# Shared down product by token halves, logits in four matmuls, and a chunk opened behind the output product

## The diff under test

Shared down product: hf gets two buffers by pair, and one step multiplies all six slices for one half (128 tokens) of a pair, opening its half of PO itself; the zero product that opened the whole bank goes. VectorE adds one chunk's shared output a step, behind yg. Logits: the high half of x1 is multiplied with both halves of gw in one matmul (36 columns), the low half with the high half of gw, so four matmuls; VectorE adds the two column groups. Opening of a chunk: its transposes, G and differences are issued behind the output product of the chunk before, ahead of that step's late fillers, and ScalarE copies its tokens there too. VectorE's dt and softplus work and u_lo move back within the step.

```diff
--- before.py
+++ after.py
@@ -150,12 +150,6 @@
         eng.wait_ge(sem, count)
 
 
-def until(eng, sem, count):
-
-    if count > 0:
-        eng.wait_ge(sem, count)
-
-
 def mamba(nc, kept, uT, u, w_in, conv_w, conv_b, dt_bias, a_log, d_skip, norm_w, w_out, gate, up, down):
 
 
@@ -187,7 +181,6 @@
         graw = sb("graw", [P, KD, GATES])
         sup = sb("sup", [P, 2, KD, 2 * F], F32R)
         sdn = sb("sdn", [P, FG, DM])
-        zero = sb("zero", [1, P], F32R)
         cw = sb("cw", [P, NG, TAPS])
         cb = sb("cb", [P, NG])
         dtb = sb("dtb", [P, NH])
@@ -241,7 +234,8 @@
         acc = sb("acc", [P, 2, DM])
         x1T = sb("x1T", [P, 2, 2, KD, PAIR], F32R)
         tok_p = sb("tok_p", [P, 1])
-        lg = sb("lg", [P, 2, QB, GATES])
+        lg2 = sb("lg2", [P, 2, QB, 2, GATES])
+        lg = sb("lg", [P, QB, GATES])
         top = sb("top", [P, QB, 8])
         topi = sb("topi", [P, QB, 8], U32)
         dl = sb("dl", [P, QB, DL])
@@ -258,7 +252,7 @@
         slf = sb("slf", [P, QB, TOPK])
         sloti = sb("sloti", [P, SLOTS, TOPK], I32)
         gs = sb("gs", [P, 2, PAIR])
-        hf = sb("hf", [P, FG, PAIR])
+        hf = sb("hf", [P, 2, FG, PAIR])
 
         win_in = sem("win_in")
         small_in = sem("small_in")
@@ -337,7 +331,7 @@
         slot_ready = sem("slot_ready")
         gs_ready = sem("gs_ready")
         h_ready = sem("h_ready")
-        dn_half = sem("dn_half")
+        dn_made = sem("dn_made")
         acc_ready = sem("acc_ready")
         dve_own = sem("dve_own")
         pool_own = sem("pool_own")
@@ -489,10 +483,9 @@
                             if j:
                                 sp.dma_start(kept.sums[j][0:NC * P, :].rearrange("(p j) d -> p j d", p=P),
                                              bc(kept.padrow[:, 0:DM], 1, [P, NC, DM])).then_inc(padded, 16)
-                    if n % 2 and n >= 5:
-                        for m in (n - 5, n - 4):
-                            sp.wait_ge(acc_ready, m + 1)
-                            sp.dma_start(kept.sums[0][m * P:(m + 1) * P, :], acc[:, m % 2]).then_inc(acc_out[m % 2], 16)
+                    for m in range(max(n - 5, 0), NC if n == STEPS - 1 else n - 4):
+                        sp.wait_ge(acc_ready, m + 1)
+                        sp.dma_start(kept.sums[0][m * P:(m + 1) * P, :], acc[:, m % 2]).then_inc(acc_out[m % 2], 16)
                 sp.dma_start(kept.x_rows[NE * REGION:NE * REGION + P, :], kept.padrow[:]).then_inc(padded, 16)
 
                 for j in range(2):
@@ -635,18 +628,15 @@
                         mm = product(bank[:, PAIR:2 * PAIR], lambda a, d: sup[:, a, d, up_cols], x)
                     mm.then_inc(pa_made, 1)
 
-                def slices_down(p, part):
-
-                    if part == 0:
-                        until(pe, acc_ready, 2 * p)
-                        pe.matmul(PO[:], zero[:], win[0:1, 0, 0, 0:2 * DM], start=True, stop=False)
-                    last = FG // 2 * (part + 1) - 1
-                    pe.wait_ge(h_ready, p * FG + last + 1)
-                    for i in range(2):
-                        for f in range(FG // 2 * part, last + 1):
-                            n = P if f < FULL else REST
-                            mm = pe.matmul(PO[:, at(i, DM)], hf[0:n, f, at(i)], sdn[0:n, f], start=False, stop=f == FULL and i == 1)
-                    mm.then_inc(dn_half, 1)
+                def go_down(m):
+
+                    p, i = m // 2, m % 2
+                    pe.wait_ge(h_ready, (p + 1) * FG)
+                    until(pe, acc_ready, m)
+                    for f in range(FG):
+                        n = P if f < FULL else REST
+                        mm = pe.matmul(PO[:, at(i, DM)], hf[0:n, p % 2, f, at(i)], sdn[0:n, f], start=f == 0, stop=f == FG - 1)
+                    mm.then_inc(dn_made, 1)
 
                 def turn_x1(m):
 
@@ -660,8 +650,38 @@
                 def logits(m):
                     pe.wait_ge(x1lo_ready, m + 1)
                     pe.wait_ge(zs_ready, min(m + 2, NC))
-                    product(PX[:, 0:GATES], lambda a, d: x1T[:, m // 2 % 2, a, d, at(m % 2)],
-                            lambda a, d: gw[:, a, d]).then_inc(lg_made, 1)
+                    for d in range(KD):
+                        pe.matmul(PX[:, 0:2 * GATES].rearrange("p (a e) -> p a e", a=2), x1T[:, m // 2 % 2, 0, d, at(m % 2)], gw[:, :, d],
+                                  start=d == 0, stop=False)
+                    for d in range(KD):
+                        mm = pe.matmul(PX[:, 0:GATES], x1T[:, m // 2 % 2, 1, d, at(m % 2)], gw[:, 0, d], start=False, stop=d == KD - 1)
+                    mm.then_inc(lg_made, 1)
+
+                def open_chunk(n):
+
+                    B, q, k = n // QB, n % QB, n // QB % 2
+                    pe.wait_ge(xc_ready, B * NG + KI)
+                    until(pe, ygT_ready, n)
+                    for j in range(KI):
+                        mm = pe.transpose(PX[:, at(j)], xc[:, k, j, at(q)], ident[:])
+                    mm.then_inc(xT_made, 1)
+                    until(pe, gm_ready, n)
+                    until(pe, btok_ready, n)
+                    until(pe, x1lo_ready, n - 1)
+                    pe.wait_ge(xc_ready, (B + 1) * NG)
+                    pe.transpose(PG[:, P:2 * P], xc[:, k, GB, at(q)], ident[:])
+                    pe.matmul(PG[:, 0:P], xc[:, k, GB, at(q)], xc[:, k, GC, at(q)], start=True, stop=True).then_inc(g_made, 1)
+
+                def differences(n):
+                    b, q, k = n // CH, n % QB, n // QB % 2
+                    pe.wait_ge(rows_ready, 2 * b + k + 1)
+                    until(pe, y1_ready, carried(n - 1) if n else 0)
+                    until(pe, E_ready, 2 * n)
+                    until(pe, state_ready, n)
+                    at_row = slice(QR * q, QR * q + QR)
+                    for j in range(2):
+                        pe.matmul(PD[j][:], csg[at_row, b % 2, k], rows[at_row, k, 4 * j:4 * j + 4],
+                                  start=True, stop=True).then_inc(diff_made, 1)
 
                 def fill(keys):
                     for key in keys:
@@ -688,34 +708,15 @@
                 project(0, 4)
                 project(0, 5)
                 sum_decays(0)
-                pe.wait_ge(prep, 2)
+                pe.wait_ge(prep, 1)
+                open_chunk(0)
+                differences(0)
                 for n in range(STEPS):
                     b, c, B, q, k = n // CH, n % CH, n // QB, n % QB, n // QB % 2
                     early, mid, late, last = fills_of(n)
                     if n == 2:
                         pe.wait_ge(more_lo, 2)
                         pe.wait_ge(sdn_in, 16 * DOWNS)
-                    if n < NC:
-
-                        pe.wait_ge(xc_ready, (B + 1) * NG)
-                        until(pe, ygT_ready, n)
-                        for j in range(KI):
-                            mm = pe.transpose(PX[:, at(j)], xc[:, k, j, at(q)], ident[:])
-                        mm.then_inc(xT_made, 1)
-                        until(pe, gm_ready, n)
-                        until(pe, btok_ready, n)
-                        until(pe, x1lo_ready, n - 1)
-                        pe.transpose(PG[:, P:2 * P], xc[:, k, GB, at(q)], ident[:])
-                        pe.matmul(PG[:, 0:P], xc[:, k, GB, at(q)], xc[:, k, GC, at(q)], start=True, stop=True).then_inc(g_made, 1)
-
-                        pe.wait_ge(rows_ready, 2 * b + k + 1)
-                        until(pe, y1_ready, carried(n - 1) if n else 0)
-                        until(pe, E_ready, 2 * n)
-                        until(pe, state_ready, n)
-                        at_row = slice(QR * q, QR * q + QR)
-                        for j in range(2):
-                            pe.matmul(PD[j][:], csg[at_row, b % 2, k], rows[at_row, k, 4 * j:4 * j + 4],
-                                      start=True, stop=True).then_inc(diff_made, 1)
                     fill(early)
                     if n < NC:
                         pe.wait_ge(xtok_ready, n + 1)
@@ -747,15 +748,16 @@
                         for j in range(KI):
                             mm = pe.transpose(PX[:, at(j)], yg[:, at(j)], ident[:])
                         mm.then_inc(ygT_made, 1)
-                    if n % 2 and 0 <= (n - 3) // 2 < PAIRS:
-                        slices_down((n - 3) // 2, 0)
-                    if n % 2 == 0 and 0 <= (n - 4) // 2 < PAIRS:
-                        slices_down((n - 4) // 2, 1)
+                    if 0 <= n - 4 < NC:
+                        go_down(n - 4)
                     if n < NC:
                         pe.wait_ge(ygT_ready, n + 1)
                         for j in range(KI):
                             mm = pe.matmul(PY[:, 0:DM], ygT[:, at(j)], wout[:, j], start=j == 0, stop=j == KI - 1)
                         mm.then_inc(o_made, 1)
+                    if n + 1 < NC:
+                        open_chunk(n + 1)
+                        differences(n + 1)
```

(65 more changed lines are left out.)

## What the kernel has to compute

```python
# mixer, per token t and head h (8 heads of 64, 128 states)
state = dA_t * state + x_t[..., None] * (dt_t * B_t)
y     = einsum('bn,bhpn->bhp', C_t, state) + x * D
yg    = y * silu(z)
x1    = layernorm(x + (yg * rsqrt(mean(yg*yg) + eps) * norm_w) @ W_out.T)

# experts, on x1
shared = (silu(x1 @ Wg.T) * (x1 @ Wu.T)) @ shared_down_w.T     # 704 wide
shared = shared * sigmoid(x1 @ sgate_w.T)
topk_w, topk_ids = top_k(softmax(x1 @ gate_w.T), 4)
out    = shared + sum over the chosen experts of coef * expert(x1)
```

## The kernel as it stood

| | us |
|---|---|
| median of 3 runs | 1223.81 (1221.66 to 1229.46) |
| profiled execution | 1221.9 |
| its span | 1220.2 |
| TensorE busy (matmul) | 1003.6 |
| VectorE busy | 757.1 |
| ScalarE busy | 598.5 |
| GpSimd busy | 577.2 |
| TensorE busy in 100 to 700 us, each 100 us | 95.5, 96.8, 94.2, 98.2, 94.8, 94.6 |
| TensorE busy in 750 to 800 us | 0.0 |

### Profiler output for the unedited kernel

One profiled execution on the slowest core, in us unless ns is written; L12 is line 12 of the kernel. 1 busy time (PEld: TensorE's weight loads), 2 busy tenths in 40 slices (PEclk: granted clock), 3 DMA queues, 4 the chain that ended last, 5 costly groups with the idle time before them and its releaser, 6 DMA issues. The chain is left out here.

```text
span 1220.2 us, 20342 instructions
## 1 busy us (share of the span) xinstructions
PE 1003.6 (82%) x6000; PEld 851.4 (70%) x6000; DVE 757.1 (62%) x2186; ACT 598.5 (49%) x1344; POOL 577.2 (47%) x508
## 2 busy tenths in 40 slices
PE   5389999999999999999999973019999999999800
PEld 4267777778777877777778762009999999999700
DVE  4457778677777677786776541544555555555456
ACT  3446456454446454564553330245555555555414
POOL 0022224453545355454544454344666666666612
PEclk8579999999999999999998886558999999999955
DMA  5000530211112101110111022675777777767585
GB/s 172 24 22 10 190 121 29 67 50 36 37 38 67 54 31 46 36 50 29 49 41 45 23 81 84 190 210 90 119 118 122 117 123 116 120 119 119 78 332 221
DMA packets 84722, 110.54 MB, mean 91 GB/s; under 512 B 12105, under 2 KB 70665, under 8 KB 84489
## 3 DMA queue, kind: packets, MB, share of 16 engines
q0 software_dynamic: 26976, 36.26, 17.9%
q1 hardware_dynamic: 56489, 68.78, 17.5%
q10 hardware_dynamic: 1152, 4.19, 0.8%
HBM read 53.21 MB, written 55.72 MB: 89 GB/s over the span
## 5 line engine op out<-in xcount | busy, mean ns | idle before, releaser
L1339 POOL DMA_INDIRECT sums<-yo,y_row x144 | 223.8, 1554 | 115.1 <-DMA sums<-yo,y_row 58.5
L1354 PE MATMUL bank<-we,xT 128*128 x864 | 180.9, 345 | 1.7 <-ACT xT L1409 1.6
L536 POOL DMA_INDIRECT x_rows<-x,sloti x128 | 136.3, 1065 | 45.3 <-issue 29.4
L1354 PEld LDWEIGHTS bank<-we,xT 128*128 128x128 f32 x864 | 138.6, 190 | 15.6 <-issue 3.3
L1506 DVE TENSOR_TENSOR hbe<-gse,bank 128x176 f32<-128x176 f32 x144 | 48.6, 338 | 154.4 <-ACT gse L1420 154.4
L1354 PE MATMUL bank<-we,hTe 88*128 x864 | 137.9, 295 | 0.0
L578 PE MATMUL bank<-x1T,sup 128*128 128x256 f32 x704 | 125.4, 302 | 3.4 <-DVE hf L1063 3.4
L1367 PE MATMUL bank<-ident,xr 128*128 128x128 f32 x288 | 56.0, 277 | 75.6 <-DMA xr<-x_rows 75.6
L565 POOL TENSOR_TENSOR rstd<-vare,half 128x1 f32<-128x1 f32 x32 | 17.9, 560 | 208.3 <-DVE vare L1189 208.3
L814 ACT ACTIVATE gs<-bank 128x256 f32<-128x256 f32 x80 | 30.7, 383 | 167.7 <-PE bank L580 167.7
L1354 PEld LDWEIGHTS bank<-we,hTe 88*128 88x128 f32 x864 | 112.1, 190 | 0.1
(11 more groups left out here) (214 smaller groups left out, 2291.8 us busy)
## 6 DMA issues: line engine op xcount, KB each, us to landing
xr<-x_rows SPq DMA_DIRECT2D x144, 132.5 KB, 2.5
ys<-sums SPq DMA_DIRECT2D x24, 512.0 KB, 10.3
sums<-padrow SPq DMA_DIRECT2D x2, 4096.0 KB, 15.4
raw_e<-in_up SPq DMA_DIRECT2D x16, 352.0 KB
uTb<-in_uT SPq DMA_DIRECT2D x8, 512.0 KB, 4.1
ut<-in_u SPq DMA_DIRECT2D x32, 128.0 KB, 2.1
sums<-acc SPq DMA_DIRECT2D x32, 128.0 KB
out_dram<-res_c ACTq DMA_DIRECT2D x8, 512.0 KB, 3.3
```

Source lines behind the costliest of these rows:

```text
L536: pool.indirect_dma_start(kept.x_rows, bass.IndirectOffsetOnAxis(ap=sloti[:, m % SLOTS, j:j + 1].bitcast(U32), axis=0), x1[:, m % SLOTS], ...
L1339: pool.indirect_dma_start(kept.sums[t % TABLES], bass.IndirectOffsetOnAxis(ap=y_row[:, r:r + 1].bitcast(U32), axis=0), yo[:, t % YO], None ...
L1354: return pe.matmul(out, x[:, a, j * P:(j + 1) * P], we[0:rows, b, bass.ds(at_col + j * width, width)], **flags)
```

## A guess before measuring

TensorE was taken to bound the kernel between about 100 and 700 us; 1223.8 less 15 (removed work) less 9 (old waits) plus 8 (new waits) gave about 1208 us, range 1197 to 1219.

## Measured

New time over old: 1.024, so slower.

| | before | after |
|---|---|---|
| median, us | 1226.62 (4 runs) | 1255.37 (1251.61 to 1259.13, 4 runs) |
| ratio to before | | 1.024, 95% interval 1.019 to 1.029 |
| profiled span, us | 1220.2 | 1252.2 |
| VectorE busy, us | 757.1 | 753.0 |
| GpSimd busy, us | 577.2 | 555.1 |

The change made the kernel slower by 2.4%, about 29 us, where 1208 us and a gain were forecast. One of four executions of the kernel with the opening put back (the first experiment) took 2494.67 us, twice any other, and is left out; apart from it the executions of each kernel agree within 1.3%. All of the loss arises in the chunk loop: y of the last chunk starts 32.2 us later in the profiled execution (733.63 against 701.48 us), and the span is 32.0 us longer.

The account below looks back on a forecast made before the run.

Parts of the forecast that it names:

- The removed work: TensorE in the chunk loop: zero products gone, 7.8 us at most, logits from six matmuls to four, 7.0 us; about 15 us.
- The step that failed: Opening moved behind the output product: no longer hides ScalarE's and VectorE's work; 0.25 us new wait in 31 steps, 8 us.
- 9 us of old waits recovered: TensorE's waits for yg (10.0 us) and btok (8.0 us) in the chunk loop: half taken back, 9 us.
- one chain, E and its mask: Behind the output product: TensorE comes to y about 1.5 us sooner, E perhaps 0.8 us sooner.
- the sum: Whole kernel: 1223.8 - 15 - 9 + 8 = about 1208 us.
- worst case of 1240 us: Silu-to-yg chain limits every step: 31 us new waits, no old ones recovered; slower by over 1% had chance 0.07.

Follow-up runs that it names:

- the first experiment: The changed kernel with the opening of a chunk and ScalarE's copy of the tokens put back at the head of the step: 0.989 of the kernel before.

## Afterwards

### Why the prediction was wrong

**The removed work was sized rightly.** The prediction took 15 us for the zero products and the two logits matmuls. With this work removed and the opening and VectorE's order left alone the kernel took 0.986 of the time before, 17 us less (10 to 24 by the interval). Logits with 36 columns passed about as fast as with 18: in one step the four matmuls took 0.48 us where the six had taken 0.66.

**The step that failed is the price of moving the opening.** The opening of a chunk (TensorE's transposes, G and the decay differences) went from the head of the step to a place ahead of the late fillers. The prediction saw that the opening's 1.53 us would no longer cover ScalarE's and VectorE's work, and put 0.25 us of new waits on a step, 8 us in all, against 9 us of old waits recovered. In place of a net 1 us less, TensorE's idle time between the third and the last chunk's y rose from 26.1 to 52.1 us, that is 26 us more. The estimate followed one chain, E and its mask. The chain that TensorE waited for most was another. VectorE works through its instructions in order, and xdt (the tokens times dt) and gm (G with its mask) of the new chunk stand behind the late fillers' hidden slices, the residual and x1 (the normalised output) of the old one. ScalarE's copy of B, btok, waits for gm, and TensorE's transposes of x1 wait for btok: 23.5 us of waits, 17 in number, against 8.0 us in 5 before.

**The main cause is the opening's move.** With the opening (and ScalarE's copy of the chunk's tokens, which goes with it) put back at the head of the step and nothing else undone, the changed kernel ran in 1204.0 to 1213.5 us, 0.989 of the time before against 1.024: the move costs about 43 us, and its loss outweighs the 17 us of removed work. In its old place the opening kept TensorE busy while VectorE went through its chain. The reverse bears this out: an estimated 48 us of useless products put where the opening had stood made the kernel only 10 to 12 us slower, and the idle time fell to 26.6 us.

**The second loss was not in the sum at all: the clock.** In the same stretch the granted clock fell from 0.98 to 0.94 of full speed. The changed kernel and the one with only the work removed have the same 3206 matmuls in the trace of that stretch; they were busy 580.65 us at 0.94 and 563.25 us at 0.97, so the slower clock goes with 17.4 us between these two. In the changed kernel's trace a wait of 2.27 us is followed by groups of matmuls that take 1.05 and 1.91 us, at a granted clock of 0.50, in place of 0.63 and 1.09 us at 1.00. The account of that stretch, which grew by 29.9 us, is then: -13.5 us of busy time for the removed work (576.74 us before, 563.25 us with only the work removed), +17.4 us for slower matmuls, +26.0 us idle. The prediction's worst case of 1240 us lay close in its waits (31 us, where 26 us of idle time were added) and was short by the clock.

**An overlap was missed too.** With the tokens copied early, GpSimd starts xs (the tokens times a factor) just as VectorE starts x1. x1 took 1.13 us on average in each step (0.53 us before), and it lies on the chain. With GpSimd held until gm was done, x1 took 0.41 us, the kernel 1237 us in place of 1255 us, and the mask of E, which the overlap then fell on, 1.13 us in place of 0.69 us for each half. In one step of the changed kernel xs ran from 446.76 to 447.80 us; x1 started 0.06 us after it and ended at 447.95 us, 0.15 us behind it, as if most of x1 had been held until xs was through. The Trainium skill, "SBUF — State Buffer" (section "SBUF: two separate sides"), calls the port pair that VectorE and GpSimd share "an exclusive lock, not a bandwidth split", held for a whole instruction by whichever of two instructions that need it starts first. This trace agrees as far as its times go: xs started first and x1 ended 0.15 us behind it. But alone x1 takes 0.41 us, so some of its time passed beside xs, and the profile's times on GpSimd are rough.

**VectorE's new order did what it was meant to do, but not more.** Of the waits that the prediction wanted to recover, those for yg did go: with the opening at the head of the step they were 11.4 us with the old order and 1.4 us with the new one, but those for btok rose from 8.1 to 13.2 us, and the time was the same within its noise (0.986 and 0.989 of before). With the old order and the moved opening the kernel took 1278 us, against 1255 us with the new one.

**A reason that fell.** By the trace alone gm's place in VectorE's order seemed the whole matter. With xdt and gm done ahead of the residual the waits for btok vanished, but the time stayed at 1257 us: 12.8 us of waits for E's mask and 7.1 us for x1 took their place, and those for hf, a hidden slice, rose from 7.1 to 9.5 us. Here the last releaser that the wait named was not the cause; the rest of the chain was late as well.

**What stays open.** How the 43 us divide between lost cover and overlap was not settled: no run took both away with the opening in its new place, and none moved the tokens' copy without the opening. The two do not simply add: with the useless products in place idle time fell to that of the kernel before although x1 still took 1.13 us, and with GpSimd held the kernel gained 13 to 18 us without any cover. The late place of u_lo, which makes the low half of u (11.1 us of waits), was tried only together with the other moves of VectorE's order.

### What to carry to other kernels

Before moving independent work away from a place, ask what it covers there: here the bound engine's work that needed nothing new was worth most directly ahead of its next wait, and moving it ahead of fillers lost 43 us. Follow every in-order engine behind that place, not one chain: here, with gm done early, TensorE waited for E's mask and for x1 in its place. Count a new wait on TensorE more than once: here 26 us of added idle time came with 17 us of slower matmuls.

### What the runs showed of the hardware that was not expected

Nearly the same total of waits can come with a different granted clock: 52.1 us of idle time in the changed kernel went with 0.94, 47.4 us with GpSimd held went with 0.97, and the busy time of the same matmuls differed by 10.9 us (580.65 and 569.77 us). In the second kernel the waits for btok had 1.1 us as their longest, in the first 2.7 us; the longest wait for u's low half was 2.3 us in both. Why the clock differs is not shown beyond that.

An operation on GpSimd that starts a moment ahead of one on VectorE can more than double the latter (x1: 0.42 to 1.13 us), and where it falls decides what it costs: on E's mask it left 2.2 us of waits for the masked E in the kernel before, on x1 it lay on the path. Not every operation is hit: hf, which reads one of its two operands from a PSUM bank, took its usual 0.42 us from 447.98 us on, in the middle of a GpSimd multiplication of 1.09 us (447.76 to 448.85 us).
